# Block-local attention with a mixture of experts: a masked k as the moving operand of the first score pass, masks in 64-row tiles, scatters in two pairs

### What is the reference?

```python
h = _layernorm(x, axis=-1) * (1 + ca) + sa
# attention: q, k, v of h @ w_qkv, 16 heads of 8, chunks of W = 64
scores = jnp.einsum('bhcqd,bhckd->bhcqk', qc, kcat) / HD ** 0.5     # kcat: chunk before and own
scores = jnp.where(mask[None, None], scores, -jnp.inf)               # own chunk: causal
attn = jax.nn.softmax(scores, axis=-1)
out = jnp.einsum('bhcqk,bhckd->bhcqd', attn, vcat)
x = x + ga * (out @ w_out)
h = _layernorm(x, axis=-1) * (1 + cb) + sb
# experts: top 2 of 8 by h @ Wg.T, softmax of the two; each silu(h @ W1.T) * (h @ W3.T) @ W2.T
x = x + gb * weighted_sum_of_the_two_experts
```

### What does the change do?

`km` is new: k, for two batches in turn, four times with three of four heads zeroed. `scores(g)` takes plain q (64 columns, stationary) and all four quads of km (4 x 128 = 512 columns, moving): 2 chunks x 4 groups = 8 calls. `qm` stays, for scores_t. The masks come from 64-row tiles of the table in `cb_sb`: 8 matmuls in scores, 4 of 512 columns in scores_t. `late32` and its eight loads are gone. POOL masks k first and q after it; DVE's half for batch 0 is now of k. A batch's four scatters become two, at the old place, and two in the next iteration, behind the k mask and a wait for `pv_done`.

```diff
-CB_USED = CB["late"][0]
+CB_USED = CB["late"][0] + W
...
-        late32 = sb("late32", [P, W + 32], BF16)
...
+        km = [sb(f"km{i}", [P, 4, WIN]) for i in range(2)]
...
+        late = cb_sb[:, CB["late"][0]:CB["late"][0] + W]
...
-            la = CB["late"][0]
-            for j in range(4):
-                sp.dma_start(late32[32 * j:32 * j + 32, 0:W], cb[0:32, la:la + W]).then_inc(ld_b, 16)
-                sp.dma_start(late32[32 * j:32 * j + 32, W:W + 32], cb[32:64, la + 32:la + W]).then_inc(ld_b, 16)
...
-                late = late32[:, 0:W].unsqueeze(1).to_broadcast([P, 4, W])
-                later = late32[:, W:W + 32].unsqueeze(1).to_broadcast([P, 4, 32])
-                for a in range(2):
-                    for j in range(4):
-                        sv = S_BANKS[j].rearrange("p (s k) -> p s k", s=4)
-                        one = group(ident_b, j)[:, 32 * j:32 * j + 32]
-                        mm(sv[64 * a:64 * a + 32, :, W:2 * W], one, group(late, j), start=True, stop=False,
-                           skip_group_check=True)
-                        mm(sv[64 * a + 32:64 * a + 64, :, W + 32:2 * W], one, group(later, j), start=True, stop=False,
-                           skip_group_check=True)
+                for n in range(2):
+                    for a in range(2):
+                        for i in range(2):
+                            sv = S_BANKS[2 * i + n].rearrange("p (s k) -> p s k", s=4)
+                            mm(half(sv, a)[:, :, W:2 * W], half(ident_b, i)[:, 64 * i:64 * i + 64],
+                               half(late, i).unsqueeze(1).to_broadcast([W, 4, W]), start=True, stop=False,
+                               skip_group_check=True)
                 if pair == 0:
...
-                    pe.wait_ge(qm_pool, b + 1)
+                    pe.wait_ge(km_pool, b + 1)
                     if b == 0:
-                        pe.wait_ge(qm_dve, 1)
-                for quad in range(4):
-                    for a in range(2):
-                        c = 2 * pair + a
-                        for j in range(4):
-                            last = mm(S_BANKS[j][64 * a:64 * a + 64, quad * P:quad * P + P],
-                                      group(qm[par], j)[:, quad, c * W:c * W + W],
-                                      group(k_sb[par], j)[:, c * W:c * W + 2 * W], start=False, stop=True,
-                                      skip_group_check=True)
+                        pe.wait_ge(km_dve, 1)
+                for a in range(2):
+                    c = 2 * pair + a
+                    for j in range(4):
+                        last = mm(half(S_BANKS[j], a), group(q_sb, j)[:, c * W:c * W + W],
+                                  group(km[par], j)[:, :, c * W:c * W + 2 * W], start=False, stop=True,
+                                  skip_group_check=True)
                 last.then_inc(s_done, 1)
...
+                if pair == 0:
+                    pe.wait_ge(qm_ready, b + 1)
                 for j in range(4):
                     mm(F_BANKS[j], group(ones_b, j), group(negt, j), start=True, stop=False, skip_group_check=True)
...
-                for j in range(4):
-                    one = group(ident_b, j)[:, 32 * j:32 * j + 32].unsqueeze(1).to_broadcast([32, 8, 32])
-                    fv = F_BANKS[j].rearrange("p (s q) -> p s q", s=8)
-                    mm(fv[64:128, :, 0:32], group(late32, j)[:, 0:W], one, start=False, stop=False,
-                       skip_group_check=True)
-                for j in range(4):
-                    one = group(ident_b, j)[:, 32 * j:32 * j + 32].unsqueeze(1).to_broadcast([32, 8, 32])
-                    fv = F_BANKS[j].rearrange("p (s q) -> p s q", s=8)
-                    last = mm(fv[96:128, :, 32:64], group(late32, j)[:, W:W + 32], one, start=False, stop=True,
-                              skip_group_check=True)
+                for n in range(2):
+                    for i in range(2):
+                        fv = F_BANKS[2 * i + n].rearrange("p (s q) -> p s q", s=8)
+                        one = half(ident_b, i)[:, 64 * i:64 * i + 64].unsqueeze(1).to_broadcast([W, 8, W])
+                        last = mm(half(fv, 1), half(late, i), one, start=False, stop=True, skip_group_check=True)
                 last.then_inc(f_done, 1)
...
-            pe.wait_ge(ld_b, 16 * 9)
+            pe.wait_ge(ld_b, 16)
...
-                    act.wait_ge(qm_pool, b)
-                if b == 1:
-                    act.wait_ge(qm_dve, 1)
+                    act.wait_ge(qm_ready, b)
...
-            dve.wait_ge(q_copied, 1)
-            dve.tensor_tensor(qm[0][:, 2:4, :], q_sb[:, :].unsqueeze(1).to_broadcast([P, 2, S]),
-                              quadmask[:, 2:4].unsqueeze(2).to_broadcast([P, 2, S]), ALU.mult).then_inc(qm_dve, 1)
+            dve.wait_ge(k_copied, 1)
+            dve.tensor_tensor(km[0][:, 2:4, :], k_sb[0][:, :].unsqueeze(1).to_broadcast([P, 2, WIN]),
+                              quadmask[:, 2:4].unsqueeze(2).to_broadcast([P, 2, WIN]), ALU.mult).then_inc(km_dve, 1)
...
-            def mask_q(b, quads):
+            def mask_q(b):
 
                 pool.wait_ge(q_copied, b + 1)
                 if b >= 2:
                     pool.wait_ge(f_done, 2 * b - 2)
-                pool.tensor_tensor(qm[b % 2][:, 0:quads, :], q_sb[:, :].unsqueeze(1).to_broadcast([P, quads, S]),
-                                   quadmask[:, 0:quads].unsqueeze(2).to_broadcast([P, quads, S]),
-                                   ALU.mult).then_inc(qm_pool, 1)
+                pool.tensor_tensor(qm[b % 2][:, :, :], q_sb[:, :].unsqueeze(1).to_broadcast([P, 4, S]),
+                                   quadmask[:, :].unsqueeze(2).to_broadcast([P, 4, S]),
+                                   ALU.mult).then_inc(qm_ready, 1)
+
+            def mask_k(b, quads):
+
+                pool.wait_ge(k_copied, b + 1)
+                if b >= 2:
+                    pool.wait_ge(s_done, 2 * b - 2)
+                pool.tensor_tensor(km[b % 2][:, 0:quads, :], k_sb[b % 2][:, :].unsqueeze(1).to_broadcast([P, quads, WIN]),
+                                   quadmask[:, 0:quads].unsqueeze(2).to_broadcast([P, quads, WIN]),
+                                   ALU.mult).then_inc(km_pool, 1)
...
-            def scatter(e):
-                rows_chosen(e)
-                for p in range(2):
-                    scatter_tile(e, p)
...
-            mask_q(0, 2)
+            mask_k(0, 2)
+            mask_q(0)
...
             for b in range(B):
                 if b + 1 < B:
-                    mask_q(b + 1, 4)
+                    mask_k(b + 1, 4)
+                if b >= 3:
+                    pool.wait_ge(pv_done, 2 * b)
+                    scatter_tile(b - 3, 1)
+                if b + 1 < B:
+                    mask_q(b + 1)
...
                 if b >= 2:
-                    scatter(b - 2)
+                    rows_chosen(b - 2)
+                    scatter_tile(b - 2, 0)
                 gate_wout(b)
+            pool.wait_ge(pv_done, G)
+            scatter_tile(B - 3, 1)
```

More of the change, by code:

```diff
@@ L199, in group, with half @@
             return t[32 * j:32 * j + 32]
+        def half(t, i):
+            return t[64 * i:64 * i + 64]
         def mod(b, which):
@@ L251, in build @@
         k_copied = sem("k_copied")
-        qm_pool = sem("qm_pool")
-        qm_dve = sem("qm_dve")
+        qm_ready = sem("qm_ready")
+        km_pool = sem("km_pool")
+        km_dve = sem("km_dve")
         v_done = sem("v_done")
@@ L1174, in _ @@
             neg_max(0)
-            dve.wait_ge(ld_b, 16 * 9)
+            dve.wait_ge(ld_b, 16)
             dve.tensor_copy(hot_sum[:, :], cb_("region"))
```

### What did one profiled run look like?

One profiled execution on the slowest core, in us unless ns is written; L12 is line 12 of the kernel. 1 busy time (PEld: TensorE's weight loads), 2 busy tenths in 40 slices (PEclk: granted clock), 3 DMA queues, 4 the chain that ended last, 5 costly groups with the idle time before them and its releaser, 6 DMA issues.

```text
span 309.0 us, 9635 instructions
## 1 busy us (share of the span) xinstructions
PE 234.9 (76%) x3654; PEld 173.3 (56%) x3655; DVE 158.3 (51%) x527; ACT 115.0 (37%) x259; POOL 109.4 (35%) x119
## 2 busy tenths in 40 slices
PE   7666898987979979797875799693099999997000
PEld 3445576766657657474553566472077877876000
DVE  2656669664934637365354254463034444443393
ACT  3214455544524424354043243131034444443250
POOL 8213132235070350624205107365023443435241
PEclk9959899999998979999579589798579999999755
DMA  5599000000010000100002002112112211210551
GB/s 132 152 405 430 10 2 4 2 14 28 2 37 4 11 28 2 40 2 20 19 2 56 15 17 61 46 52 67 53 44 60 59 44 54 54 45 29 169 192 57
DMA packets 16880, 19.46 MB, mean 63 GB/s; under 512 B 2962, under 2 KB 15382, under 8 KB 16586
## 3 DMA queue, kind: packets, MB, share of 16 engines
q1 hardware_dynamic: 14170, 14.44, 14.6%
q0 software_dynamic: 2240, 4.28, 4.2%
q10 hardware_dynamic: 432, 0.20, 0.2%
HBM read 13.04 MB, written 6.13 MB: 62 GB/s over the span
## 4 chain that ended last, share of the span: by engine, by line
PE 48%; issue 18%; DVE 8%; ACT 7%; DMA 5%; SPq 5%; another core or an unknown queue 4%; POOL 3%; DVEq 0%; POOLq 0%; ACTq 0%
PE pair L745 7%; PE pair L720 6%; PE pair L560 6%; PE pair L722 6%; ACT pt L832 4%; PE pair L736 3%; PE pair L534 3%; PE pair L500 3%; PE pair L575 2%; DVE fin_b L1311 2%; POOL qm L1352 2%; DMA x_all<-x 2%; PE pair L469 2%; DVE nd L993 2%
## 5 line engine op out<-in xcount | busy, mean ns | idle before, releaser
L1406 POOL DMA_INDIRECT ranked<-y_sb,ix_u x36 | 35.5, 987 | 54.3 <-ACT y_sb L918 42.4
L993 DVE TENSOR_REDUCE nd<-pair 128x8 f32<-128x1024 f32 x32 | 37.6, 1218 | 32.5 <-remote 19.4
L1287 DVE TENSOR_TENSOR gated<-pair,act 128x352 f32<-128x352 f32 x36 | 18.9, 524 | 47.6 <-PE pair L722 39.6
L832 ACT ACTIVATE pt<-pair 128x1024 f32<-128x1024 f32 x32 | 32.8, 1029 | 27.3 <-PE pair L544 27.3
L1339 POOL TENSOR_TENSOR rstd<-veps,cf_sb 128x2 f32<-128x2 f32 x8 | 6.0, 747 | 84.2 <-DVE veps L1033 84.2
L1363 POOL DMA_INDIRECT routed<-pay,row_u x32 | 31.8, 994 | 9.1 <-issue 9.1
L560 PE MATMUL pair<-pt,v_lane 128*32 128x64 f32 x1024 | 27.2, 241 | 8.4 <-issue 8.0
L745 PE MATMUL pair<-we_sb,gated_t 128*128 x216 | 31.6, 285 | 1.6 <-ACT y_sb L918 1.6
L720 PE MATMUL pair<-we_sb,x_t 128*128 x72 | 29.2, 489 | 2.3 <-issue 1.8
L745 PEld LDWEIGHTS pair<-we_sb,gated_t 128*128 128x128 f32 x216 | 28.3, 199 | 2.3 <-issue 2.3
L500 PE MATMUL pair<-k_sb,qm 32*64 32x128 f32 x1024 | 25.4, 291 | 5.3 <-POOL qm L1352 1.6
(11 more groups left out here) (167 smaller groups left out, 390.1 us busy)
## 6 DMA issues: line engine op xcount, KB each, us to landing
we_sb<-we SPq DMA_DIRECT2D x1, 4352.0 KB, 18.3
xt_in<-routed SPq DMA_DIRECT2D x36, 64.5 KB
mod_bc<-mod_rows SPq DMA_DIRECT2D x1, 2048.0 KB, 8.2
fin_y<-ranked SPq DMA_DIRECT2D x8, 256.0 KB, 4.9
out<-fin_b SPq DMA_DIRECT2D x8, 128.0 KB, 1.8
x_all<-x SPq DMA_DIRECT2D x1, 896.0 KB, 5.5
ranked<-y_sb,ix_u POOLq DMA_INDIRECT x36, 2.3
routed<-pay,row_u POOLq DMA_INDIRECT x32
```

The lines of the kernel that those rows point to most:

```text
L832: act.activation(pt[:, 2 * half:2 * half + 2, :].rearrange("p j k -> p (j k)"), src[:, :], ACT.Exp).then_inc(done, 1)
L993: dve.tensor_reduce(nd[:, :, 2 * half:2 * half + 2, 0].rearrange("p s j -> p j s"), src[:, :].rearrange("p (j s k) -> p j s k", j=2, s=4), ...
L1406: pool.indirect_dma_start(ranked[:, :], bass.IndirectOffsetOnAxis(ap=ix_u[q][:, 0:1], axis=0), y_sb[q][:, :], None, bounds_check=TOPK * TO ...
```

### How long did it take before?

| what | us |
|---|---|
| median of 3 runs (lowest, highest) | 313.97 (309.85, 314.17) |
| the profiled execution | 310.88 |
| its span in the profile | 309.0 |
| TensorE matmul busy, 3654 instructions | 234.9 |
| TensorE weight load busy, 3655 instructions | 173.3 |
| VectorE busy | 158.3 |
| ScalarE busy | 115.0 |
| GpSimd busy | 109.4 |

### Faster or slower?

New time over old: 0.936, so faster.

The kernel after takes 292.81 us (median of 4 runs, 291.38 to 296.05) where the kernel before, measured beside it, takes 312.34 (309.85 to 314.17): a ratio of 0.936, 95% interval 0.925 to 0.947. Some executions of any of these kernels run at a lower granted clock and take longer; medians here hold all runs, ratios leave those out. The profiled execution took 293.57 us, its span is 291.6, against 309.0 before. So 17.4 us of the span went; the forecast had 11.9.

What follows compares the result with a forecast made beforehand. TensorE held during scatter bursts was taken as the bound. Holds -15.0, masks +1.1, start +1.6 and batch 0 +0.4 sum to -11.9: profiled 310.9 becomes 299.0, plus 3.1 for the median, 302 us; range 293 to 311.

Steps and rivals of the forecast that it cites:

- The hold: During scatter bursts, until about 0.7 us after, PE does about 16 instructions a us; splitting bursts gives -15.0 us in all.
- T: Time mark in a scatter batch: the start of its odd scores, 0.26 us before the score matmuls.
- four batches: Attention batches with scatters lose 1.8 us each, not 4.1: 68.0 against 76.9, -8.9; the step after them -4.0.
- The second pair: Later two scatters of a batch: scores_t ends 0.8 us late; 32 gate and transpose instructions behind it cost 2.0 us.
- Rival (a): Second pair's hold on scores_t, gate and transposes gives most back: batches lose 3.5 us, total 310; chance 0.18.
- First part: Score pass: 64 matmuls and 64 weight loads become 16 each; 0.2 us less outside a hold, counted as nothing.
- Last burst: Last scatters hit only the output matmuls, which ACT awaits 3.93 us; half the burst gains about -2.1.
- Masks: 64x64 masks of scores_t take 0.60 us for 0.53: 1.1 us in all; 3.7 more if second rounds cost mode changes.
- Start: Longer k and q masks on POOL delay the inverse deviation, norm and neg_max(0): +1.6; 2.8 or 0.7 otherwise.
- Lock in batches 1 and 2: POOL's q mask directly behind k's may keep two DVE steps up to 1 us each: taken as nothing.
- (c): Hold costs only what its own two scatters cost, and scores_t slips by before it: 295; chance 0.18.
- (b): Hold has fixed length, some 5.9 us from each burst's start; two bursts run into one: about 328; chance 0.06.

Runs made afterwards that it cites:

- a1: Kernel after with a batch's four scatters back in one burst at the old place; new score pass and masks stay: 312.33 us, ratio 1.006.
- b2: Kernel before with only the masks changed to 64-row tiles: 310.92 us, ratio 1.000.
- b1: Kernel before with only the four scatters split into two pairs: 293.87 us, where the kernel before had 311.26.
- c4: Kernel before with 64-row masks and scatters in two pairs, without the new score pass: 298.31 us, ratio 0.965.
- d4_after_again: Kernel after, unchanged, run and profiled once more as a base for other runs: 292.05 us.
- a2_start: Kernel after with POOL's inverse deviation of batch 1 moved ahead of batch 0's q mask: 292.42 us, ratio 0.945.
- c3_late_four: Kernel after with all four scatters of a batch at the second place, behind the next batch's k mask: 299.83 us, ratio 0.968.
- e1: c4 with the first scatter pair held back until the odd pair's scores are done: 295.22 us, ratio 0.941.
- e2: Kernel after with each 512-column score matmul written as four of 128, neighbours in different 32-row groups: 308.69 us.
- e3: a2_start with scatters as one, two and one, the fourth also waiting for the even pair's P.V: 289.57 us, ratio 0.925.
- d2: Kernel after with each 512-column score matmul written as four of 128, neighbours in the same 32-row group: 344.29 us, ratio 1.102.

### Why was the prediction wrong?

The direction was right, for the reason given: bursts of indirect scatters hold PE, and splitting them frees it. Without the split the other edits are worth nothing (a1, b2), and the split alone takes as little time as everything together (b1). The forecast was 302 in 293 to 311; the kernel takes 292.8. The holds were to give 15.0 us and gave 21.7 by the ruler, the start and the early batches were to cost 3.1 with the masks and cost 4.3. By its own steps:

- **The hold (the step that failed).** "While POOL issues indirect scatters ... PE gets through about 16 instructions a us, of whatever size". The rate shows only behind a dense run. In the new pass a burst of two is nearly over before one has gone through: it meets 8 masks and 16 scores, where the breaks quoted here come after 39 to 55 matmul records (L554 x39, x40 and x46, L552 x47, masks and L497 8 + 47). I had every instruction slowed from the onset and added 1.8 us to a scatter batch, 17.0 for 15.2. It takes 15.9, which is 0.7 more than 15.2 and 0.2 more than this kernel's own batch without scatters (15.7). With T at 85.95, DVE starts at T+2.2, as forecast; the output matmuls end at T+4.4 for 4.7, and the even scores start at T+8.9 (94.81) for 10.2. So most of the error lies over the second pair. Terms: four batches -13.3 for **-8.9**, the fifth -7.3 for **-4.0**.
- **The second pair** was to cost 0.8 us at scores_t and 2.0 us over the 32 instructions behind it, some part of the 1.8. From the end of the output matmuls to the even scores it is 4.5 us, where 4.4 pass without scatters (T+4.07 to T+8.44), and the rows around 92.54 have their undisturbed lengths. Rival (a) fell with this.
- **"First part ... I count it at nothing"** came out for the kernel as a whole: with four scatters it gains nothing (a1), and the pairs alone are as fast as the change (b1). Inside, it moves time about: the fifth step is 17.2 us in b1 and 15.0 here, a scatter batch 16.3 and 15.9, and the start and the early batches give that back. It does count beside the new masks: pairs and masks without the new pass take 298.3 (c4). I priced each edit alone; they act together.
- **Last burst**: -1.1 for **-2.1**, the later work included.
- **Masks**: right for their own length. L539 takes 0.62 us; I had 0.60. By the Trainium skill's rule (TensorEngine Tiling (Array Packing), "Tiling Modes") that a mode change drains TensorE I had feared 0.23 us more, a figure from rows 8; here no such cost shows. What I did not look for: beside the old pass and two pairs they cost 1 us a batch (c4 against b1, which differ in them alone).
- **Start**: right, for **+1.6**. It is +1.4 at L1327 in d4_after_again, where POOL's k mask starts at 11.65; the +2.6 of the first profile includes copies that came 1.5 us late ahead of both masks. At batch 1 the ruler is 3.7 us late in the one and 2.3 in the other (52.80), for the 2.0 of start and batch 0. Taking the q mask out of that way (a2_start) gains too little to measure.
- **Lock in batches 1 and 2**: I took 0, far bound 2. Both DVE steps were blocked in batch 1 (L989 2.22 us, L992 1.82, each 0.19 when alone), where one was before (L997 1.48). From the odd masks to the even ones it is 8.5 us there (L487 at 39.33 and 47.87) for 7.9 before, so about 0.6 us lost. The Trainium skill, SBUF — State Buffer, "Who interferes with whom", says that one holder keeps the lock for its whole instruction; the rows agree, and they show what it does not say: DVE came in between two queued masks of POOL.

```profile
43.19 2.32 POOL L1353 TENSOR_TENSOR km<-k_sb,quadmask 128x1280 f32<-128x1280 f32 x1 [3.25 <-ACT k_sb L813]
43.34 2.22 DVE L989 TENSOR_TENSOR nd<-nd 128x16 f32<-128x16 f32 x1
45.47 1.89 POOL L1344 TENSOR_TENSOR qm<-q_sb,quadmask 128x1024 f32<-128x1024 f32 x1
45.59 1.82 DVE L992 TENSOR_TENSOR nd<-nd 128x16 f32<-128x16 f32 x1
```

- **Rivals.** (c), 295, was nearest, and so was its reason, a hold that costs no more than its own two scatters. (b), a hold of fixed length, is excluded: DVE waits 0.84 us.

What holds PE stays open. The runs show when it is held and for how long, and not by what.

### What carries over to other kernels?

Where one engine issues indirect DMAs in a row, look at what another does in those microseconds and count its instructions, not its columns: in the kernel after, two scatters with some 3 us to the next two were nearly free, three cost 0.9 us a batch, four over 3. Put a burst where TensorE has few or long instructions, and don't price an edit alone when another edit decides whether its instructions lie on the path. A wait that places a transfer better can make its buffer late: read who waits for the landing.

### What did the runs show of the hardware that was not expected?

- A burst of scatters slows TensorE behind a dense run of matmuls with their weight loads; then groups of 2 to 6, mostly, follow every 0.73 us until 0.3 to 0.7 us behind the last scatter. The dense run was 39 to 55 matmul records in the rows quoted, but 31 in the fifth burst of the kernel after and 15 in c3_late_four, where the burst had run for 4 us. So it is no fixed number, and the store of the theory is not shown; e1, e2 and e3 fit it as to where the breaks come.
- In the kernel before and in b1 the records of the score pass run to their end in 1.7 us while DVE hears of it only when the burst is over (a lag of 4.0 to 4.7 us with four scatters, about 2.0 with two, 0.1 without any); in c4 and e2 the records themselves have the clumps. Why b1 (293.9, 16.3 us a batch) is faster than c4 (298.3, 17.4), which differs only in its masks, is not settled.
- Four matmuls in a row on one 32-row group take 68 ns each (4.10/60, d2), against 19 ns (1.2/64, e2) when neighbours use different groups. They also write one PSUM bank in d2 and different ones in e2, so which of the two costs the time is not separated.
